# The output projection of an attention and sign-weight feed-forward layer, with the residual and the operand sums moved

**Trace summary.** How to read it: one execution, slowest core, us unless ns; L and a number is a source line. 1 busy time by engine, 2 the same in 40 slices (tenths; PEclk the granted TensorE clock), 3 DMA queues, 4 the chain that set the end, 5 groups by cost and what they waited for, 6 DMA issues and landing times.

```text
span 1613.4 us, 19855 instructions; the slowest of 8 cores (1600.7 to 1613.4 us)
## 1 busy us (share of the span) xinstructions
PE 1523.8 (94%) x7171; PEld 686.0 (43%) x7184; DVE 898.4 (56%) x781; ACT 463.6 (29%) x573; POOL 469.1 (29%) x292
## 2 busy tenths in 40 slices
PE   3899999899987999999999799999999999999899
PEld 1444444344433444444444344444444444444344
DVE  3239887798797445345344752844553553554653
ACT  0247887689400111111111000332211111211000
POOL 3001121110011233233233235884322322323331
PEclk9999999999998999999999899999999999999999
DMA  9942326211223212212235856442121121133852
GB/s 195 154 125 34 47 41 104 40 30 24 84 100 105 66 53 62 66 53 63 67 77 114 225 144 135 68 72 54 61 72 48 61 72 48 61 98 94 242 134 88
DMA packets 72383, 140.33 MB, mean 87 GB/s; under 512 B 5984, under 2 KB 45536, under 8 KB 72160
## 3 DMA queue, kind: packets, MB, share of 16 engines
q1 hardware_dynamic: 44352, 90.81, 18.7%
q0 software_dynamic: 25632, 39.86, 16.0%
q10 hardware_dynamic: 2304, 8.39, 1.4%
HBM read 125.15 MB, written 28.57 MB: 95 GB/s over the span
## 4 chain that ended last, share of the span: by engine, by line
PE 79%; DMA 7%; DVE 6%; issue 4%; ACT 2%; SPq 1%; POOL 0%; DVEq 0%; ACTq 0%; POOLq 0%
PE ps L538 54%; PE ps L435 12%; PE ps L462 6%; PE ps L469 2%; DMA wkp_sb<-w_kp 2%; PE ps L413 2%; DMA h_d<-st 1%; PE ps L405 1%; DMA h_sb<-h_d 1%; DVE t_sb L978 1%; DMA accb<-acc_d 1%; PE ps L497 1%; DVE mem L839 1%; SPq L1223 1%; DMA wg<-k12t 1%
## 5 line engine op out<-in xcount | busy, mean ns | idle before, releaser
L538 PE MATMUL ps<-h_sb,wg 128*128 128x512 f16 x1792 | 409.0, 382 | 14.0 <-DVE po L906 10.0
L1156 POOL TENSOR_TENSOR ws<-wg,ws 128x2048 fp8e4<-128x2048 fp8e4 x39 | 149.5, 3832 | 523.5 <-DVE ws L936 523.5
L538 PE MATMUL ps<-t_sb,ws 128*128 128x512 f16 x1280 | 292.6, 382 | 8.2 <-DVE accb L1000 8.2
L987 DVE TENSOR_TENSOR X<-ps,X 128x512 f32<-128x512 f32 x96 | 65.7, 685 | 378.1 <-PE ps L538 378.1
L538 PEld LDWEIGHTS ps<-h_sb,wg 128*128 128x128 fp8e4 x1792 | 175.8, 98 | 229.5 <-issue 21.0
L435 PE MATMUL ps<-xn_sb,w 128*128 128x512 f16 x1024 | 229.3, 379 | 5.0 <-ACT h_sb L551 2.5
L1151 POOL TENSOR_TENSOR ws<-wg 128x2048 fp8e4<-128x2048 fp8e4 x39 | 149.5, 3833 | 184.0 <-DVE wg L923 152.6
L538 PEld LDWEIGHTS ps<-t_sb,ws 128*128 128x128 fp8e4 x1280 | 125.9, 98 | 162.2 <-issue 13.7
L538 PE MATMUL ps<-t_sb,w 128*128 128x512 f16 x640 | 147.9, 385 | 9.9 <-DVE X L987 7.8
L435 PEld LDWEIGHTS ps<-xn_sb,w 128*128 128x128 fp8e4 x1024 | 98.7, 98 | 130.4 <-issue 14.4
L923 DVE TENSOR_SCALAR wg<-wg 128x1536 int32<-128x1536 int32 x40 | 141.3, 3533 | 9.2 <-DMA wg<-k12t 9.1
(11 more groups left out here) (107 smaller groups left out, 1369.3 us busy)
## 6 DMA issues: line engine op xcount, KB each, us to landing
wg<-k12t SPq DMA_DIRECT2D x40, 768.0 KB, 5.3
h_d<-st SPq DMA_DIRECT2D x30, 384.0 KB, 3.2
w<-k12t SPq DMA_DIRECT2D x40, 256.0 KB, 5.5
xt<-x_tm SPq DMA_DIRECT2D x16, 512.0 KB, 13.4
k0r<-k0t POOLq DMA_DIRECT2D x64, 128.0 KB, 2.7
k0r<-k0b POOLq DMA_DIRECT2D x64, 128.0 KB, 2.8
acc_d<-ob SPq DMA_DIRECT2D x8, 1024.0 KB, 4.4
accb<-acc_d SPq DMA_DIRECT2D x16, 512.0 KB, 6.0
```

The source lines that it names most:

```text
L538: mm = e.matmul(ps, lhsT=w[:, kc, :], rhs=operand(nm, i, kc), start=(kc == 0 and nm in ("P1", "P2", "P5")), stop=(kc == 15), skip_group_ch ...
L987: e.tensor_tensor(x[:], bank(key), x[:], op=ALU.add).then_inc(drained[U[key][1]], 1)
L1156: e.tensor_tensor(ws[g][:, 2, :], a12, ws[g][:, 0, :], op=ALU.subtract, saturate=False).then_inc(r_s34, 1)
```

**Timings so far.**

- time, median of 3: 1611.79 us (1611.75 to 1614.31)
- profiled execution: 1614.96 us; span of its slowest core 1613.4 us, of the others from 1600.7
- TensorE (PE) busy: 1523.8 us, 94%
- VectorE (DVE) busy: 898.4 us, 56%
- ScalarE (ACT) busy: 463.6 us, 29%
- GpSimd (POOL) busy: 469.1 us, 29%
- first and last scaling of the output projection start: 419.8 and 492.4 us
- first of the sums `s1` on TensorE, first layer-1 product: 404.38 and 492.06 us

**Task.**

```python
xn = _layernorm(x)
x = x + _L0_attn_ref(xn, ...) + _L0_ffn_ref(xn, k0, k1, k2, s0, s1, s2)

# attention: D = 1024, CHUNK = 64
key, value, query = x @ Wk + bk, x @ Wv + bv, x @ Wq + bq
key_phase = tanh(key @ Wkp + bkp) * phase_scale
query_phase = tanh(query @ Wqp + bqp) * phase_scale
mem_real = cumsum over each chunk of 64 (value * cos(key_phase))
mem_imag = cumsum over each chunk of 64 (value * sin(key_phase))
retrieved = (mem_real * cos(query_phase) + mem_imag * sin(query_phase)) / sqrt(d)
normed = (retrieved - mu) * rsqrt(var + 1e-05) * ln_g + ln_b
return x + (normed @ Wo + bo)          # x is xn here

# feed-forward: weights are +1 where the boolean is true, else -1
h = s0 * dense(k0, concat([x, -x]));  h = relu(h) * 2     # 2048 -> 4096
h = s1 * dense(k1, h);                h = relu(h) * 2     # 4096 -> 4096
h = s2 * dense(k2, h)                                     # 4096 -> 1024
```

**Modification.**

- VectorE's `residual` is gone. ScalarE adds the bias while it copies `po` to `ob` (`biased`); `acc_d` no longer holds the normalized tokens.
- `x_fm` is copied in DRAM to a new tensor `xx_d` (four copies on the sync queue, behind the token loads), and GpSimd's queue adds the normalized tokens to it with eight accumulating DMAs, one in every fourth unit. The end of the kernel adds `xx_d` instead of `x_fm`.
- `s1` and `s2` of the first token tile, their mean and their variance are made in units 28 to 30; `mem` has one buffer instead of two. The transposes of the later tokens come one unit later.
- In the projection VectorE does T1 early, the code and the weight sums next, then T2 and T3. ScalarE makes squares, means and reciprocal deviations between its bias additions.
- The first layer-1 weights are asked for ahead of the stores of `ob`, the second after the sixth store instead of after the last.

```diff
...
-UNIT_XT = {7 + i: 8 + i for i in range(8)}
+UNIT_XT = {8 + i: 8 + i for i in range(8)}
 U_BIAS, U_SUM = 18, 21
+U_S1, U_S2 = 29, 30
 def wo_order():
-    yield "s1", 0, 0
     for t in range(NT):
         for c in range(8):
-            if t == 0 and c == 3:
-                yield "s2", 0, 0
             if t + 1 < NT and c == 4:
...
             use(("wobias",), 4 + u % 2)
+        if u == U_S1:
+            use(("s1", 0), 4 + u % 2)
+        if u == U_S2:
+            use(("s2", 0), 4 + u % 2)
         use(("k", u), u % 2)
...
     h2_d = nc.dram_tensor("h2_d", [128, 3, 16, 512], F16, kind="Internal").ap()
+    xx_d = nc.dram_tensor("xx_d", [D, TOK], F32, kind="Internal").ap()
+    xx_v = xx_d.rearrange("(c p) t -> p c t", p=128)
     acc_v = acc_d.rearrange("(c p) t -> p c t", p=128)
     def sb(name, shape, dtype, off):
...
-    mem = [sb(f"mem{i}", [128, 2, 512], F32, o + 4096 * i) for i in range(2)]
-    o += 8192
+    mem = sb("mem", [128, 2, 512], F32, o)
+    o += 4096
+    mean0 = sb("mean0", [128, 512], F32, o)
+    rs0 = sb("rs0", [128, 512], F32, o + 2048)
+    o += 4096
-    mean2 = sb("mean2", [128, 512], F32, O_TMP)
-    var2 = sb("var2", [128, 512], F32, O_TMP + 2048)
-    rs2 = [sb(f"rs2_{i}", [128, 512], F32, O_TMP + 10240 + 2048 * i) for i in range(2)]
+    mean2 = [mean0] + [sb("mean2", [128, 512], F32, O_TMP)] * 3
+    rs2 = [rs0] + [sb(f"rs2_{i}", [128, 512], F32, O_TMP + off) for i, off in enumerate((10240, 12288, 2048))]
...
             mm.then_inc(filled[U[key][1]], 1)
+        def stat_sum(what, t):
+            key = (what, t)
+            ps = take(e, key)
+            if what == "s1":
+                e.wait_ge(r_ret, 16 * (t // 2) + 15 + t % 2)
+            else:
+                e.wait_ge(r_rsq, t + 1)
+            for i in range(8):
+                mm = e.matmul(ps, lhsT=ones[:], rhs=ret_t(i, t) if what == "s1" else rsq[min(t, 1)][:, i, :],
+                              start=(i == 0), stop=(i == 7))
+            mm.then_inc(filled[U[key][1]], 1)
         for dc in range(8):
...
                 transpose_x(UNIT_XT[u])
+            if u in (U_S1, U_S2):
+                stat_sum("s1" if u == U_S1 else "s2", 0)
             if u == U_BIAS:
...
                          AF.Square).then_inc(r_rsq, 1)
+        def mean_of(t):
+            full(e, ("s1", t))
+            if t >= 2:
+                e.wait_ge(r_var, t)
+            e.activation(mean2[t][:], bank(("s1", t)), AF.Identity, scale=1.0 / D).then_inc(drained[U["s1", t][1]], 1)
         emptied(e, ("bias", "k"))
...
         for u in range(NU):
-            if u == 4:
+            if u == 5:
                 ln_rstd(2, 8, 16)
...
             relu(e, ("l0", 0, u), h1[:, u, :], tcol("sg", 0))
+            if u + 1 == U_S1:
+                mean_of(0)
             if u + 1 < NU:
...
                 squares(0)
-        def mean_of(t):
...
-        mean_of(0)
-        for t in range(NT):
+        def ret_rstd(t):
+            e.wait_ge(r_var, t + 1)
+            e.activation(rs2[t][:], rs2[t][:], AF.Ln, bias=col("eps2")).then_inc(r_lnv2, 1)
+            e.wait_ge(r_lnv2, t + 1)
+            e.activation(rs2[t][:], rs2[t][:], AF.Exp, scale=-0.5).then_inc(r_rs2, 1)
+        def biased(n):
+            t, c = n // 8, n % 8
+            h = n // 4
+            if c % 4 == 0 and h >= 2:
+                e.wait_ge(d_acc[h % 2], 16 * (h // 2))
+            emptied(e, ("o", t, c))
+            e.activation(ob[h % 2][:, c % 4, :], po[n % 3][:], AF.Identity, bias=tcol("bwo", c)).then_inc(r_acc, 1)
+        ret_rstd(0)
+        squares(1)
+        e.wait_ge(r_mul, 2)
+        for n in range(32):
+            t, c = n // 8, n % 8
+            biased(n)
             if t + 1 < NT:
-                squares(t + 1)
-            e.wait_ge(r_var, t + 1)
-            e.activation(var2[:], var2[:], AF.Ln, bias=col("eps2")).then_inc(r_lnv2, 1)
-            e.wait_ge(r_lnv2, t + 1)
-            if t >= 2:
-                e.wait_ge(r_acc, 8 * (t - 1))
-            e.activation(rs2[t % 2][:], var2[:], AF.Exp, scale=-0.5).then_inc(r_rs2, 1)
-            if t + 1 < NT:
-                mean_of(t + 1)
+                if c == 1 and t:
+                    squares(t + 1)
+                if c == 4:
+                    mean_of(t + 1)
+                if c == 7:
+                    ret_rstd(t + 1)
         def copy_out(nm, i):
...
         e.wait_ge(r_acc, 32)
-        e.wait_ge(d_acc[0], 64)
-        e.wait_ge(d_acc[1], 64)
         for gr in range(2):
...
                     copy_out("P6", i)
+                    if i == 0:
+                        e.wait_ge(d_acc[0], 64)
+                        e.wait_ge(d_acc[1], 64)
                     if is_l1(i + 1):
...
         def memory(u):
-            m = mem[u % 2]
+            m = mem
             emptied(e, ("v", u))
...
             e.wait_ge(r_bound, u + 1)
-            if u >= 2:
-                e.wait_ge(r_ret, u - 1)
+            if u:
+                e.wait_ge(r_ret, u)
             e.tensor_tensor_scan(m[:].rearrange("p a t -> p (a t)"), mask[:], bnd[:].rearrange("p a t -> p (a t)"),
...
         def retrieve(u):
...
             e.wait_ge(r_comb, u + 1)
-            e.tensor_tensor(ret_t(c, t), mem[u % 2][:, 0, :], mem[u % 2][:, 1, :], op=ALU.add).then_inc(r_ret, 1)
+            e.tensor_tensor(ret_t(c, t), mem[:, 0, :], mem[:, 1, :], op=ALU.add).then_inc(r_ret, 1)
         def diff0(n):
...
                             op=ALU.subtract, saturate=False).then_inc(r_w0, 1)
+        def variance(t):
+            v = rs2[t]
+            emptied(e, ("s1", t))
+            e.tensor_tensor(v[:], mean2[t][:], mean2[t][:], op=ALU.mult).then_inc(r_msq, 1)
+            full(e, ("s2", t))
+            e.wait_ge(r_msq, t + 1)
+            e.scalar_tensor_tensor(v[:], bank(("s2", t)), 1.0 / D, v[:], op0=ALU.mult,
+                                   op1=ALU.subtract).then_inc(drained[U["s2", t][1]], 1)
+            emptied(e, ("s2", t))
+            e.tensor_scalar(v[:], v[:], 0.0, None, op0=ALU.max).then_inc(r_var, 1)
         for n in range(3):
...
                 ln_stats(9 + 2 * u)
-            if 5 <= u < 13:
-                ln_norm(u + 3)
+            if 6 <= u < 14:
+                ln_norm(u + 2)
+            if u + 1 == U_S2:
+                variance(0)
             if u + 1 < NU:
...
                         op=ALU.add).then_inc(r_mul, 1)
-        def variance(t):
...
         def scaled(n):
...
                 e.wait_ge(r_rs2, t + 1)
-            if n == 2:
+            if n == 0:
                 e.wait_ge(r_ret, NU)
...
                 e.wait_ge(r_acc, n - 2)
-            e.tensor_tensor(po[n % 3][:], bank(key), rs2[t % 2][:], op=ALU.mult).then_inc(drained[U[key][1]], 1)
-        def residual(n):
-            t, c = n // 8, n % 8
-            h = n // 4
-            if n == 0:
-                e.wait_ge(r_mul, 2)
-            if c % 4 == 0 and h >= 2:
-                e.wait_ge(d_acc[h % 2], 16 * (h // 2))
-            emptied(e, ("o", t, c))
-            e.scalar_tensor_tensor(ob[h % 2][:, c % 4, :], po[n % 3][:], tcol("bwo", c), xn_t(c, t),
-                                   op0=ALU.add, op1=ALU.add).then_inc(r_acc, 1)
+            e.tensor_tensor(po[n % 3][:], bank(key), rs2[t][:], op=ALU.mult).then_inc(drained[U[key][1]], 1)
         def code(i):
...
                                    op1=ALU.add).then_inc(drained[U[key][1]], 1)
-        variance(0)
-        scaled(0)
-        for n in range(1, 32):
+        for n in range(32):
             scaled(n)
-            residual(n - 1)
             if n % 8 == 7 and n < 31:
                 variance(n // 8 + 1)
+            if n in (1, 3, 5, 9):
+                if n == 1:
+                    emptied(e, ("l0", 0, 31))
+                sum_t1(0, 0, *sum_batches(0, 0)[n // 2 if n < 9 else 3])
+            if n == 10:
+                code(0)
             if n == 13:
-                code(0)
-            if n in (17, 19, 21, 23):
-                if n == 17:
-                    emptied(e, ("l0", 0, 31))
-                sum_t1(0, 0, *sum_batches(0, 0)[(n - 17) // 2])
-            if n == 24:
                 weight_sums(0)
-            if n in (25, 27, 29):
-                if n == 25:
+            if 18 <= n < 22:
+                if n == 18:
                     full(e, ("o", 1, 7))
-                sum_t2(0, 0, *sum_batches(0, 0)[(n - 25) // 2])
-        residual(31)
-        sum_t2(0, 0, *sum_batches(0, 0)[3])
+                sum_t2(0, 0, *sum_batches(0, 0)[n - 18])
+            if 24 <= n < 28:
+                if n == 24:
+                    e.wait_ge(d_xn[0], 64)
+                sum_t3(0, 0, *sum_batches(0, 0)[n - 24])
         def period(i):
...
             if j == 0:
-                if gr == 0:
-                    for b in sum_batches(0, 0):
-                        sum_t3(0, 0, *b)
                 code(i + 1)
...
             e.dma_start(wv[n % 2][:].rearrange("p k n -> p (k n)"), wv_in[n % 8]).then_inc(d_wv[n % 2], 16)
```

(53 more changed lines are left out.)

**Forecast.** The prediction took VectorE, not TensorE, to set the pace in the output projection, with TensorE the limit after the change. Its terms: 1611.8 - 19 + 1 + 7 = 1601 us, range 1590 to 1613.

**After the run.** The kernel now needs 1.1% more time.

| | before | changed |
|---|---|---|
| time, median | 1611.79 us (1611.75 to 1614.31); 1613.05 us with a fourth execution of 1772.51 us | 1631.49 us (1629.74 to 1632.43) |
| ratio | | 1.0114, 95% interval 1.010 to 1.0127: slower, by less than 2% |
| TensorE busy | 1523.8 us | 1521.0 us |
| VectorE busy | 898.4 us | 877.3 us |
| ScalarE busy | 463.6 us | 485.4 us |

A forecast was written before the change was run, and what follows sets the result against it.

The forecast's parts named there:

- 19 us gained in the projection: Output projection: taking 29.9 us of additions off VectorE starts the first layer-1 product near 471 to 473 us, not 492.
- 1 lost to sums moved into the units: Units before the projection: the first token sums and their variance move there, costing one or two us of the gain.
- 7 lost to an 8.4 MB copy in DRAM: Early units: GpSimd's value weights and a layer-0 weight for VectorE come late because of the copy, 7 us on the path.
- what the copy holds up: Early units: GpSimd's queue waits for the copy, then sends a 1 MB accumulation, before loading value weights TensorE uses at 163.09.
- The forecast mechanism: Early units: GpSimd's queue waits for the copy and so loads value weights late; VectorE waits likewise; 7 us lost.
- The rate of the copy: Behind the token loads at about 102 us: 8.4 MB at some 200 GB/s, ending near 155 to 165 us.
- The case that the prediction named against itself: Early units: eight cores copying get half the rate, copy ends near 190, stall over 25 us, time about 1622; slower 0.13.
- 38 x 1.73 = 66 us: Projection: TensorE becomes the limit, with 32 results and 6 token sums at 1.73 us each from 404.4 us.

**Why the prediction was wrong.**

It forecast 1601 us (1590 to 1613) and the kernel took 1631.5, about 1.1% slower than before instead of faster. Its terms were: 19 us gained in the projection, 1 lost to sums moved into the units, 7 lost to an 8.4 MB copy in DRAM. The last one sank it.

**The main cause.** The copy of the raw input from DRAM to DRAM, four DMAs of 2 MB issued at 103 us while the first units run, starves TensorE of value weights: it stands 32.2 us for them at one go in unit 4, of 36.5 us in all. With the copy and the eight DMAs that add the normalized tokens to it taken out (the output then lacks these tokens), the kernel took 1597.6 us; with the copy alone added to the kernel before, that one took 1635 to 1638 instead of 1612. So the copy and what hangs on it cost 34 us, not 7.

**The step that failed: what the copy holds up.** The prediction let only GpSimd's queue wait for the copy, and took a load as safe once it was issued. But the load that TensorE missed was issued at 129.80 us, ahead of that wait. It landed at 175.2, after 45.4 us, where such a load took 4.0 to 4.7 us in the median in the kernel before (cores 6 and 4). With the wait moved out of the early units the time was still 1630.0 us. What held the load was the size of the copy's packets, 41.5 KB each against about 1 KB: with the same bytes copied in pieces of 2 KB, and done at the same 172 us, the load landed after 16 us, while the copy still ran. The Trainium skill, page "DMA: Bandwidth & Descriptors", section "Queues, rings and completion order", states that each DMA engine takes turns between its queues at packet granularity and drains a whole packet before it switches. The trace agrees: from 120 to 160 us the engines passed 146 packets of the copy and 147 of GpSimd's loads. The count is not always one for one: with the pieces of 2 KB it was 1085 to 432 (130 to 145 us).

**The forecast mechanism was there too, but hidden and mis-sized.** The prediction's 7 us stood for GpSimd's queue, which waits for the copy before it issues further value weights. In the run with 2 KB pieces, GpSimd's wait for the copy lasted until 172.7 us, the next value weights were issued at 175.6 instead of about 151, and TensorE stood 29.0 us, four times the 7 us forecast. Two parts of it were too small: the wait ended at 172.7 and not at 155 to 165, and the load, behind a 1 MB accumulating DMA and four other loads, then took 15.5 us to land instead of 4 or 5. Two blocks stood one behind the other, and each was enough: removing either alone gave 1630.0 and 1628.4 us, removing both cut TensorE's wait for these weights to between 5.4 and 14.6 us on the eight cores, and gave 1603.5 and 1615.3 us in two executions.

**The rate of the copy.** The prediction took 200 GB/s from two windows of loads at 301 and 192 GB/s and called the DMA engines full in both, though the second shows a share of 0.77; it let the copy end at 155 to 165 us. From 120 to 160 us the copy moved 6.37 MB, 159 GB/s, in 97% of the engines' time, and it ended at 172. The case that the prediction named against itself, a copy at half the 200 GB/s that ends near 190 us and a time of 1622 us, named the right culprit for a partly wrong reason: the rate was a fifth below the forecast and not half, and it too named no block but GpSimd's wait. Each copied byte is read and written, so 159 GB/s are 318 GB/s of memory traffic of one core. The Trainium skill, page "HBM Reference", section "Specifications (TRN2)", gives about 358 GB/s as one core's share when both cores of a pair stream; no run here tells whether the memory or the DMA engines set the limit.

**The gain was right in kind, and a fifth too large.** That VectorE set the pace and TensorE would after the change is what the trace shows: products of the projection wait for nothing on VectorE any more, and without the copy it takes 70.2 us from the first product to the first of layer 1. The rest of the change alone gained 14.7 us, not 18. The term that missed is the 19 us of the projection with the 1 us set against it. The forecast let 38 x 1.73 = 66 us of work run without a gap from 404.4 us, where the first tile's sums began, and took 1 us for the move of two of these sums into the units. These two are 3.5 us of TensorE, and one of them makes it wait 4.3 us there for ScalarE's squares; other waits ahead of the projection shrank, such as one of 2.5 us. On core 6 the projection so starts at 408.8 us, 3.7 us after the first sums of the kernel before (405.2), and the sums of squares of later tiles wait another 4.3 us:

```profile
388.21 3.51 PE L458 MATMUL ps<-rsq,ones_sb 128*128 128x512 bf16 x8 [4.27 <-ACT rsq L646]
...
408.83 7.07 PE L516 MATMUL ps<-ret_sb,wo_sb 128*128 128x512 bf16 x32
...
PE ps L458 <- ACT rsq L646: 4.3, 2, 2.7
```

On core 6 layer 1 so began 12.1 us earlier (479.0 against 491.1 us), where 19 to 21 had been forecast.

**A smaller price.** Of the 36.5 us, 4.3 fall at 304 to 308 us. There a load issued at 289.1 took 19.0 us; it stands in GpSimd's queue behind 2 MB of output weights and one of the accumulating DMAs. Neither the kernel before with the copy alone nor the changed kernel without copy and adds has such a second wait on any core, and five of eight cores of the changed kernel have one. That points to the adds, but they were not tested by themselves.

**What to carry to other kernels.**

A large DRAM-to-DRAM transfer is no free background work: look up which small loads are in flight or due while it runs, and how large its packets are. A load that is issued in time is not yet a load that lands in time. When one removed wait gives nothing, look in the trace for the next wait behind it before the theory is dropped: here two causes in series each explained nearly the whole loss, and only removing both showed it.

**What the runs showed of the hardware.**

- Eight cores that each copy DRAM to DRAM moved 156 to 172 GB/s per core with the 16 DMA engines busy (6.23 to 6.90 MB from 120 to 160 us). In pieces of 2 KB it was 134 to 160 GB/s (5.36 to 6.40 MB), yet the copy ended at about the same time: GpSimd's wait for it was over at 167 to 176 us, against 167 to 174 with packets of 41.5 KB.
- Beside packets of 41.5 KB the loads of another queue passed one packet of about 1 KB for each of the copy's (147 and 146 from 120 to 160 us, core 3), and so waited for nearly the whole copy.
- A load of 256 KB took 45.4 us to land beside packets of 41.5 KB, 16 us beside packets of 2 KB, and 4.0 us in the median with the queues nearly empty (core 6 of the kernel before).
- After a standstill of 32 us TensorE came back at the lower of its two clocks: in the windows from 150 to 170 us the granted clock is 0.50, and the eight matmuls at 175.49 took 3.57 us instead of 1.89.
- From the first layer-1 product to the end core 6 took 1118.5 us before, 1114.5 in the changed kernel and 1118.6 without the copy. Its granted clock in the stretch from 400 to 500 us after that product was 0.95, 0.97 and 0.93, and from 1000 to 1100 us after it 0.95, 0.98 and 0.98. Each hundredth is about 1 us of such a stretch, which accounts for the differences within about 1 us.
